# Key-major cross attention: context splitting moved off GpSimd, the normalisation moved to ScalarE, TensorE's pair program written out

### What does this kernel compute?

```python
x = x + L0_xattn(layernorm(x), ctx)     # 8 heads of 64, over 1601 keys
x = x + L0_attn(layernorm(x))           # causal, 16 heads of 16
x = x + L0_ffn(layernorm(x))
x = x + L1_xattn(layernorm(x), ctx)     # 16 heads of 64, over 1601 keys
x = x + L1_attn(layernorm(x))
x = x + L1_ffn(layernorm(x))            # 64 experts, top 8, and a shared one

def xattn(x, context, Wq, Wk, Wv, Wout, bout):
    q, k, v = x @ Wq, context @ Wk, context @ Wv          # split into heads
    attn = softmax(q @ k.T / sqrt(64))
    return merge_heads(attn @ v) @ Wout + bout
```

### What was edited?

- The casts of the next batch's context go from VectorE to ScalarE (`context_cast`, ahead of `zero_turned`), and their rests from GpSimd to VectorE (`context_rest`, after `rests` of group 2). GpSimd splits only the first batch's context, before the loops.
- The two multiplications of `normalise` go from VectorE to ScalarE; VectorE keeps the reciprocal (`denominators`).
- The order within a pair changes on ScalarE, VectorE and TensorE: the rests come in group order 2, 3, 0, 1; a fourth bank of scores stands ahead of `turn_result`; five of the bank maxima stand at the end of the pair before, where there were four.
- TensorE's pairs of batches are written out by a Python loop. ScalarE and VectorE keep their register loops.

```diff
...
             cx, cr = cx_of(par), cr_of(par)
             if n == 0:
                 v.wait_ge(L.raw, 48 * (b + 1))
-            if n in (0, 2):
-                if not isinstance(b, int) or b >= 2:
-                    v.wait_ge(L.pv, 4 * L.nq * (b - 1)) if n else v.wait_ge(L.scores, BANKS * L.nq * (b - 1))
-                elif L.g0:
-                    v.wait_ge(L0.pv, 4 * L0.nq * (B - 1 + b)) if n else v.wait_ge(L0.scores, BANKS * L0.nq * (B - 1 + b))
-            if n == 0:
                 i = v.tensor_copy(cx[:, 0, 0:NK], raw0[:, 0:NK])
             elif n == 1:
                 i = v.tensor_copy(cx[:, 2, 0:NK], raw1[:, 0:NK])
...
                     v.wait_ge(L.rows, 32 * (b + 1))
                 i = v.tensor_copy(cr[:, lo:hi, 0:CD], rawR[:, lo * CD:hi * CD].rearrange("p (t c) -> p t c", c=CD))
             i.then_inc(L.cast, 1)
+
+        def context_cast(s, L, b, par, n):
+
+            cx, cr = cx_of(par), cr_of(par)
+            if n in (0, 2):
+                s.wait_ge(L.rows, 32 * (b + 1)) if n else s.wait_ge(L.raw, 48 * (b + 1))
+                if not isinstance(b, int) or b >= 2:
+                    s.wait_ge(L.pv, 4 * L.nq * (b - 1)) if n else s.wait_ge(L.scores, BANKS * L.nq * (b - 1))
+                elif L.g0:
+                    s.wait_ge(L0.pv, 4 * L0.nq * (B - 1 + b)) if n else s.wait_ge(L0.scores, BANKS * L0.nq * (B - 1 + b))
+            if n == 0:
+                i = s.copy(cx[:, 0, 0:NK], raw0[:, 0:NK])
+            elif n == 1:
+                i = s.copy(cx[:, 2, 0:NK], raw1[:, 0:NK])
+            else:
+                lo, hi = ROWS[n - 2]
+                i = s.copy(cr[:, lo:hi, 0:CD], rawR[:, lo * CD:hi * CD].rearrange("p (t c) -> p t c", c=CD))
+            i.then_inc(L.cast, 1)
+
+        def context_rest(v, L, b, par, n):
+
+            cx, cr = cx_of(par), cr_of(par)
+            v.wait_ge(L.cast, SPLITS * b + n + 1)
+            if n == 0:
+                i = v.tensor_tensor(cx[:, 1, 0:NK], raw0[:, 0:NK], cx[:, 0, 0:NK], ALU.subtract)
+            elif n == 1:
+                i = v.tensor_tensor(cx[C1:P, 2, 0:NK], raw1[C1:P, 0:NK], cx[C1:P, 2, 0:NK], ALU.subtract)
+            else:
+                lo, hi = ROWS[n - 2]
+                i = v.tensor_tensor(cr[:, lo:hi, CD + 1:2 * CD + 1],
+                                    rawR[:, lo * CD:hi * CD].rearrange("p (t c) -> p t c", c=CD),
+                                    cr[:, lo:hi, 0:CD], ALU.subtract)
+            i.then_inc(L.prep, 1)
 
         def context_rests(g_, L, batches):
...
 
         GROUPS = ((0, 4), (4, 8), (8, 12), (12, 13))
         TURN = {0: 1, 1: 2, 3: 3, 2: 4}
-        MET = {0: 1, 1: 2, 2: 3, 3: 4}
         BANKS = 7
         TOPS = 7
...
                         pe.wait_ge(L.prep, SPLITS * (b + 1))
                     if not (isinstance(k, int) and k == 0):
                         pe.wait_ge(L.on, 2 * k)
-                pe.wait_ge(L.rest, 4 * k + TURN[g])
+                pe.wait_ge(L.rest, 4 * k + g + 1)
             lo, hi = GROUPS[g]
             if part is not None:
                 lo, hi = lo + 2 * part, lo + 2 * part + 2
...
             w, c = span(g)
             s.wait_ge(x_shift, 3 * (L.k0 + k) + (1, 2, 3, 3)[g])
             if not (isinstance(k, int) and k == 0):
-                s.wait_ge(L.rest, 4 * (k - 1) + TURN[g])
+                s.wait_ge(L.rest, 4 * (k - 1) + g + 1)
             s.activation(Pf[0:w, c], PSf[0:w, c], ACT.Exp).then_inc(L.exp, 1)
 
         def heads_of(s, L, k, g):
             w, c = span(g)
             if not (isinstance(k, int) and k == 0):
-                s.wait_ge(L.pv, 4 * (k - 1) + MET[g])
+                s.wait_ge(L.pv, 4 * (k - 1) + g + 1)
             s.wait_ge(L.exp, 4 * k + TURN[g])
             s.copy(pth[0:w, c], Pf[0:w, c]).then_inc(L.head, 1)
+
+        def normalise(s, L, k):
+            s.wait_ge(x_rden, L.k0 + k + 1)
+            if not (isinstance(k, int) and k == 0):
+                s.wait_ge(L.otr, k)
+            for x in range(2):
+                s.activation(On[:, x, :], pv_ps[:, x, 0:CD], ACT.Copy, scale=rden[:, x:x + 1]).then_inc(L.on, 1)
 
         def store_heads(s, L, k):
             s.wait_ge(L.otr, k + 1)
...
 
         def rests(v, L, k, g):
             w, c = span(g)
-            v.wait_ge(L.head, 4 * k + TURN[g])
+            v.wait_ge(L.head, 4 * k + g + 1)
             v.tensor_tensor(ptl[0:w, c], Pf[0:w, c], pth[0:w, c], ALU.subtract).then_inc(L.rest, 1)
 
-        def normalise(v, L, k):
+        def denominators(v, L, k):
             v.wait_ge(L.pv, 4 * (k + 1))
             v.reciprocal(rden, pv_ps[:, :, CD]).then_inc(x_rden, 1)
-            if not (isinstance(k, int) and k == 0):
-                v.wait_ge(L.otr, k)
-            v.wait_ge(x_rden, L.k0 + k + 1)
-            for x in range(2):
-                v.tensor_scalar(On[:, x, :], pv_ps[:, x, 0:CD], rden[:, x:x + 1], None, ALU.mult).then_inc(L.on, 1)
 
         def store_rests(v, L, k):
             v.wait_ge(L.oh, 2 * (k + 1))
...
                         attend(pe, *before, 2)
                         attend(pe, *before, 3)
                     if more:
-                        for n_ in range(3):
+                        for n_ in range(4):
                             scores(pe, *after_, n_)
                     if prev:
                         turn_result(pe, L, k - 1)
                     if more:
-                        for n_ in range(3, BANKS):
+                        for n_ in range(4, BANKS):
                             scores(pe, *after_, n_)
-                        pe.wait_ge(s_mask, 1)
-            pair(0, False, True)
-            over_batch_pairs(pe, 1, pair)
+            for i in range(PAIRS):
+                pair(2 * i, i == PAIRS - 1, i == 0)
             for g in range(4):
                 attend(pe, L, B - 1, L.pairs - 1, (B - 1) % 2, n == 1, g)
...
                     k = b * n + s_
                     prev = not (start and s_ == 0)
                     more = s_ < 2 * n - 1 or not last
+                    for part in CONTEXT_AT[n].get(s_ % n, ()):
+                        if s_ < n or not last:
+                            context_cast(s, L, b + s_ // n + 1, (s_ // n + 1) % 2, part)
+                        elif L is L0:
+                            context_cast(s, L1, 0, 0, part)
                     zero_turned(s, L, k)
                     store_row(s, L, k)
-                    for g in range(2):
-                        exponentials(s, L, k, g)
-                    for g in range(2):
-                        heads_of(s, L, k, g)
-                    for g in (3, 2):
-                        exponentials(s, L, k, g)
+                    exponentials(s, L, k, 0)
+                    exponentials(s, L, k, 1)
+                    heads_of(s, L, k, 0)
+                    exponentials(s, L, k, 3)
                     if more:
                         first_bank(s, L, k + 1)
-                    heads_of(s, L, k, 3)
+                    heads_of(s, L, k, 1)
+                    if prev:
+                        normalise(s, L, k - 1)
+                    exponentials(s, L, k, 2)
                     if prev:
                         store_heads(s, L, k - 1)
                     heads_of(s, L, k, 2)
+                    heads_of(s, L, k, 3)
             first_bank(s, L, 0)
             pair(0, False, True)
             over_batch_pairs(s, 1, pair)
+            normalise(s, L, L.pairs - 1)
             store_heads(s, L, L.pairs - 1)
...
                     k = b * n + s_
                     prev = not (start and s_ == 0)
                     more = s_ < 2 * n - 1 or not last
-                    for i in range(5, 8):
+                    for i in (6, 7):
                         tops_of(v, L, k, i)
                     row_maxima(v, L, k)
                     if prev:
-                        rests(v, L, k - 1, 3)
                         rests(v, L, k - 1, 2)
                     for part in CONTEXT_AT[n].get(s_ % n, ()):
                         if s_ < n or not last:
-                            context_head(v, L, b + s_ // n + 1, (s_ // n + 1) % 2, part)
+                            context_rest(v, L, b + s_ // n + 1, (s_ // n + 1) % 2, part)
                         elif L is L0:
-                            context_head(v, L1, 0, 0, part)
+                            context_rest(v, L1, 0, 0, part)
                     if prev:
-                        normalise(v, L, k - 1)
+                        rests(v, L, k - 1, 3)
+                        denominators(v, L, k - 1)
                     rests(v, L, k, 0)
+                    if more:
+                        tops_of(v, L, k + 1, 1)
                     rests(v, L, k, 1)
                     if more:
-                        tops_of(v, L, k + 1, 1)
                         tops_of(v, L, k + 1, 2)
+                        tops_of(v, L, k + 1, 3)
                     if prev:
                         store_rests(v, L, k - 1)
                     if more:
```

(12 more changed lines are left out.)

### What did one profiled run look like?

How to read it: one execution, slowest core, us unless ns; L and a number is a source line. 1 busy time by engine, 2 the same in 40 slices (tenths; PEclk the granted TensorE clock), 3 DMA queues, 4 the chain that set the end, 5 groups by cost and what they waited for, 6 DMA issues and landing times.

```text
span 1392.2 us, 31604 instructions
## 1 busy us (share of the span) xinstructions
PE 1255.7 (90%) x12172; PEld 1034.0 (74%) x12172; DVE 1001.6 (72%) x2019; ACT 648.9 (47%) x1119; POOL 379.0 (27%) x198
## 2 busy tenths in 40 slices
PE   6888898888986698999999799999998988999997
PEld 2577787776553345999999699999885657888886
DVE  4688888886548545777777577777764547999887
ACT  3344444443344343455455255545542434555554
POOL 3244444334214100121112022112200204444443
PEclk8799999999988767999999899999999789999999
DMA  5833333330500000030230303040002003333330
GB/s 161 262 84 84 84 84 82 83 83 1 144 1 0 0 0 1 1 85 31 54 85 1 85 2 84 2 137 2 24 9 91 1 1 94 113 113 103 112 102 17
DMA packets 71042, 87.13 MB, mean 63 GB/s; under 512 B 6784, under 2 KB 65040, under 8 KB 70928
## 3 DMA queue, kind: packets, MB, share of 16 engines
q1 hardware_dynamic: 70928, 85.55, 21.7%
HBM read 85.01 MB, written 0.52 MB: 61 GB/s over the span
## 4 chain that ended last, share of the span: by engine, by line
PE 67%; DVE 20%; issue 7%; ACT 4%; DMA 1%; DVEq 1%; SPq 0%; POOL 0%; ACTq 0%
PE PS L460 18%; PE PS L512 7%; PE PS L514 7%; PE PS L516 7%; DVE raw L1486 3%; PE PS L375 3%; DVE PT L574 3%; PE PS L1366 3%; DVE A L596 2%; PE PS L1396 2%; PE PS L490 2%; PE PS L1377 2%; PE PS L883 2%; PE PS L758 2%; PE PS L909 1%
## 5 line engine op out<-in xcount | busy, mean ns | idle before, releaser
L460 PE MATMUL PS<-QA,CX 128*128 128x256 f16 (+1 forms) x1872 | 314.7, 278 | 28.1 <-DVE QB L611 23.5
L512 PE MATMUL PS<-CR,A 128*128 128x193 f16 (+1 forms) x1248 | 312.3, 250 | 8.1 <-issue 6.3
L514 PE MATMUL PS<-CR,A 128*128 128x192 f16 (+1 forms) x1248 | 314.6, 252 | 0.0
L516 PE MATMUL PS<-CR,A 128*128 128x193 f16 (+1 forms) x1248 | 310.2, 249 | 2.8 <-issue 2.8
L460 PE MATMUL PS<-QB,CX 128*128 128x256 f16 (+3 forms) x1248 | 243.9, 278 | 0.0
L596 DVE TENSOR_TENSOR A<-Pr,A 128x1024 f16<-128x1024 f32 x192 | 237.8, 1278 | 6.0 <-ACT A L552 5.9
L460 PEld LDWEIGHTS PS<-QA,CX 128*128 128x128 f16 x1872 | 185.7, 100 | 59.8 <-issue 30.0
L574 DVE TENSOR_TENSOR PT<-PS,PT 128x512 f32<-128x512 f32 x240 | 165.6, 690 | 24.1 <-issue 6.7
L545 ACT ACTIVATE Pr<-PS 128x1024 f32<-128x1024 f32 x192 | 155.2, 862 | 45.9 <-PE PS L490 45.9
L345 POOL TENSOR_TENSOR CR<-rawR,CR 128x768 f16<-128x768 f32 (+1 forms) x48 | 96.1, 2024 | 262.2 <-DVE CR L327 262.1
L552 ACT CAST A<-Pr 128x1024 f16<-128x1024 f32 x192 | 166.2, 895 | 0.0
(11 more groups left out here) (211 smaller groups left out, 1962.3 us busy)
## 6 DMA issues: line engine op xcount, KB each, us to landing
rawR<-ctx_dram SPq DMA_DIRECT2D x16, 1152.0 KB
QA<-fn_expert_gate_up_w_dram SPq DMA_DIRECT2D x64, 256.0 KB, 2.7
raw<-ctxT_dram SPq DMA_DIRECT2D x16, 800.5 KB, 5.4
raw<-ctxT_dram SPq DMA_DIRECT2D x32, 400.2 KB, 7.6
QA<-L_ffn_expert_down_w_dram SPq DMA_DIRECT2D x64, 128.0 KB, 2.5
QB<-L_ffn_w_dram SPq DMA_DIRECT2D x2, 1024.0 KB, 10.5
WQK<-L_xattn_Wq_dram SPq DMA_DIRECT2D x1, 1024.0 KB, 8.8
WVO<-L_xattn_Wo_dram SPq DMA_DIRECT2D x1, 1024.0 KB, 8.0
```

What stands on the lines that cost most here:

```text
L460: i = pe.matmul(PSf[0:w, o:o + W2].rearrange("p (x c) -> p x c", x=2), CX[:, cx + c * 1602 + t * P:cx + c * 1602 + t * P + w], q, start=(m ...
L512: pe.matmul(pv_ps[:, x, :], head, cr[0:w, t, 0:CD + 1], start=(t == 0 and x == 0), stop=False, skip_group_check=True)
L514: pe.matmul(pv_ps[:, x, 0:CD], head, cr[0:w, t, CD + 1:2 * CD + 1], start=False, stop=False, skip_group_check=True)
L516: i = pe.matmul(pv_ps[:, x, :], rest, cr[0:w, t, 0:CD + 1], start=False, stop=(t == KT - 1), skip_group_check=True)
```

### What were the times without the change?

| what | before |
|---|---|
| time, median of 3 | 1392.58 us (1387.38 to 1394.71) |
| profiled execution, its own time | 1393.96 us |
| span of that execution | 1392.2 us |
| TensorE busy (PE) | 1255.7 us, 90% |
| VectorE busy (DVE) | 1001.6 us, 72% |
| ScalarE busy (ACT) | 648.9 us, 47% |
| GpSimd busy (POOL) | 379.0 us, 27% |
| PE in the chain that ended last | 67% of the span; DVE 20%, issue 7% |
| `rests`, VectorE, line 596, whole kernel | 192 instructions, 237.8 us |
| `heads_of`, ScalarE, line 552, 128x1024 | 895 ns each |

### Faster or slower?

The edit saved 3.1% of the run time.

The kernel takes 1348.85 us (median of 4, 1336.06 to 1350.96) against 1389.98 us before (median of 4, 1386.07 to 1394.71). The ratio is 0.9691, 95% interval 0.9628 to 0.9755: 41 us, or 3.1%, faster.

A forecast was written before the change was run, and what follows sets the result against it. The prediction took TensorE to bound the second layer's loop and VectorE to set the end in the first layer's. From 1392 us it took 33 for the first layer and 5 for the loop turn: about 1354 us, range 1334 to 1372.

The forecast's parts named there:

- What bounds the loops: Second layer's loop: TensorE is the bound, about 15.1 us a pair, so gains of VectorE or GpSimd there are worth little.
- The first layer's mechanism: First layer's loop: the scores' last bank waits 23.5 us for stored result's rests, behind exponential rests of 1.77 against 1.02 us.
- The first layer's size: First layer's loop: 15 pairs save at best 3.2 us each, 48 us; less a third, 33 us in the sum.
- The two things that the third was taken off for: First layer's pairs: group 3's rests behind up to 3.5 us of context work can hold attend; ScalarE's casts precede the zeroing.
- The argument by VectorE's sum: First layer's loop: VectorE's work falls from 229 to 190 us, 12.7 us a pair, under TensorE's 15.1.
- The loop turn: Second layer's loop turn: TensorE lost 6.34 + 2.85 us; VectorE still loops, so TensorE will wait there; 5 us saved.
- The way to the other side: ScalarE's transfer waits before zeroing move the shift back over 3 us a first-layer pair, about 1400 us; slower given 0.03.

### Why was the prediction right, and where it erred?

The main cause of the 41 us is that GpSimd no longer works beside VectorE in the pair loops. With its subtractions moved to VectorE and nothing else changed, the kernel before went from 1390.85 to 1363.17 us; with the subtractions alone put back on GpSimd, the changed kernel went from 1348.85 to 1412.80 us. The other two parts are smaller. TensorE's written-out program is one: with its loop alone put back the changed kernel took 1359.12 us, 10.3 us more. The casts and the normalisation on ScalarE, with the new order, are the other. Over the stretches where the change acts (the start and the pairs of both layers), the profiles divide the 42.9 us saved into about 21 for GpSimd's leaving, 12 for the moves to ScalarE with the new order, and 10 for TensorE's program, taken in this order.

- **What bounds the loops: right.** The second layer's pairs were forecast to gain nothing, being bound by TensorE. They take 15.23 us before and after, except at the loop turn.
- **The first layer's mechanism: right.** The forecast put the lost time on VectorE's exponential rests, slowed while GpSimd works, ahead of the stored result's rests (`store_rests`) that TensorE's last score bank waits for. The rests fell from 1.77 us to 1.02, and that wait of 23.5 us in the loop is gone. The Trainium skill, "SBUF — State Buffer", section "SBUF: two separate sides", says that VectorE and GpSimd share a port pair under an exclusive lock: whichever starts first has it to the end of its instruction. The trace agrees: with the subtractions back on GpSimd in the changed kernel, a cast of 8 columns that began 1.87 us behind GpSimd's instruction took 1.23 us and ended 0.04 us behind it, against 0.19 us otherwise, and maxima that began ahead of GpSimd's instruction kept their 0.42 us.
- **The first layer's size: right, a little high.** 33 us were forecast, as 48 less a third for the new order (which is 32); 27.4 us came. The 48 were themselves too many: they took 18.3 us a pair and a floor of 15.1, where 14 pairs of 18.04 us over the 15.23 us of a pair that TensorE bounds leave 39.3. Of these some 26 came. The two things that the third was taken off for did occur in the changed kernel: TensorE waits 6.5 us in 14 pairs for the rests (in the pair at 170.46 us, for group 3's, which stand behind 2.89 us of context work), and 4.6 us for ScalarE's zeroing behind its casts. They make 11.1 of the 13.3 us that the 14 pairs still lie above the floor.
- **The argument by VectorE's sum: the step that failed in the reasoning.** The forecast counted VectorE down to 12.7 us a pair, under TensorE's 15.1, as the reason for the gain. The count was good (181.91 / 14 = 13.0 us), but it was not the reason for the larger part. With nothing but the subtractions moved from GpSimd to VectorE, VectorE had the same sum as before, 15.6 against 15.5 us a pair, and the pairs still fell from 18.04 to 16.88 us; with the subtractions back on GpSimd in the changed kernel the sum was 13.4 us and the pairs took 18.78. What counts is whether VectorE is held up in the pieces that TensorE waits for.
- **The casts and the normalisation on ScalarE, and the new order, are worth less and only together with GpSimd's leaving.** From the kernel with the subtractions alone moved to the changed one the first layer's pairs fall by another 0.70 us, from 16.88 to 16.18; with GpSimd still at work the same moves lengthen them by 0.74 us, from 18.04 to 18.78.
- **The loop turn: mis-sized.** 5 us were forecast, 12.0 came in the profiles. The step that failed was that VectorE, which lost 6.72 us at the same place and still loops, would make TensorE wait. In the changed kernel VectorE passes its turn without a gap, and with TensorE's loop put back TensorE alone had gaps, 5.05 and 2.14 us, while VectorE had none. The wait that was forecast does exist elsewhere: with the subtractions back on GpSimd in the changed kernel, VectorE had a gap of 2.35 us at its turn, TensorE waited 2.65 us for it, and that pair took 19.64 us against some 16.2 for the others. With the subtractions moved in the kernel before, VectorE's gap was 7.09 us. What decides whether VectorE has a gap there was not tried and stays open.
- **The way to the other side: seen, and small.** The forecast named one way to a slower kernel, that ScalarE waits for the context's transfer and moves TensorE's shift back by over 3 us a pair. ScalarE does wait for the transfer ahead of the zeroing, 8.0 us in six waits of the first layer's loop, 2.3 us at the longest, but TensorE's waits for the zeroing, 4.6 us in all and 1.7 at the longest, stay well under that.

The two errors of size, 33 against 27.4 us and 5 against 12.0, nearly cancel, by luck: 1354 us were forecast and 1348.85 measured.

### What carries over to other kernels?

An engine that is off the critical path can still hold up the one that is on it: look for instructions of VectorE that take longer beside GpSimd's, and ask what waits for them, before adding up VectorE's work. A reordering that brings GpSimd's work next to short instructions on the critical path can cost more than it gives: with GpSimd still at work, the new order and the moves to ScalarE made 1412.80 us of 1390.85. Where a register loop's body is long, look for "issue" gaps at the turn; writing out the program of the bounding engine took them away here.

### What did the runs show of the hardware?

With the subtractions back on GpSimd in the changed kernel, VectorE's instructions that read PSUM were not held up by GpSimd: the reduction kept its 424 ns, the bank maxima their 690 and 420 ns, the latter beside GpSimd in each of 14 pairs. Instructions in SBUF alone rose in the mean, a cast of 8 columns from 185 to 1411 ns and a maximum of 128x256 from 425 to 1198 ns. In the kernel before, 30 exponential rests ran into a subtraction of GpSimd's in the first layer's loop, and each of them ended 1.07 to 1.08 us behind it: they did not run slower, they waited and then took nearly their usual time.

The loop turn has a price for TensorE only in the second layer, whose body is twice as long. The DMA view of the kernel before shows why that may be. In the second turn of the second layer, 794 to 916 us, instructions were fetched in blocks of 16 KB on queue q8:

```profile
q14 instruction: 3, 0.02, 0.1%
q8 instruction: 11, 0.18, 0.6%
```

In the first layer, from 190 to 270 us, which holds the loop turn and most of the second turn, no block came on q8 at all, and no "issue" gap of TensorE's matmuls stands there:

```profile
q1 hardware_dynamic: 4427, 7.57, 35.9%
q14 instruction: 1, 0.01, 0.0%
```

In the changed kernel, where only TensorE's pairs are written out, six blocks came on q8 in the same window, so q8 is taken to carry TensorE's program:

```profile
q8 instruction: 6, 0.10, 0.5%
```

So a body of half the size, some 0.09 MB as an estimate from the 0.18 MB above, ran its second turn out of what had been fetched before. The Trainium skill, "Runtime: NRT & Kernel Launch", section "Instruction fetch mechanics", says that a taken branch whose target is not in the engine's current window of two instruction pages forces a fetch before execution goes on; the gaps at the second layer's turn agree with it. The same section says that prefetch is purely sequential, without an instruction cache; the first layer's second turn, for which no block was fetched, differs, and there the measurement decides.

After TensorE's gap at the turn of the kernel before, its granted clock read 0.50 (1.2 GHz) from 792 to 798 us where it had read 1.00, so the pair lost 12.0 us for gaps of 6.34 and 2.85.
